# First attention on eight cores: each chunk's own logits enter the bank of scores as two TensorE products with halves of the identity

## The chip, the cores and the metric

One Trainium2 chip, all 8 cores. Each core holds one half of one of four batches and they exchange nothing. The time is device microseconds of the slowest core for one execution of the whole program. The engines are TensorE (PE in the profile, its weight loads PEld), the Vector engine (DVE), ScalarE (ACT), GpSimd (POOL) and SyncE (SP).

## The reference, cut to what matters

The program is two transformer layers, each an attention and a feed-forward part with rounded (FP4-like) weights. The change touches the first attention alone, a path attention with 32 heads of width 8 over 512 tokens:

```
Mw     = strict_lower(w w^T * beta);  rhs = strict_lower(w k^T * beta)
Bmat   = solve_triangular(Mw + I, rhs)
logits = (q k^T - incl(q w^T) Bmat) * 8**-0.5      # masked to i >= j
p      = softmax(logits);  o = p v
```

The kernel does not solve the triangular system. It cuts the 512 tokens into 64 chunks of 8. A first stage, the *sweep*, works inside all chunks at once; it gives the logits of every chunk with itself (the tile `lg`, 8 columns for each chunk, with the part above the diagonal set to -1e30) and the maps that carry keys over a chunk. A second stage, *path_attention*, then walks over the chunks in order and takes the keys before each chunk (`z`) through its map.

## The kernel before, in words

The 32 heads lie in two groups of 16 (NG = 2, index r), and 16 heads times 8 tokens fill the 128 partitions. The order of work in path_attention is a list of 128 entries, chunk 0 of group 0, chunk 0 of group 1, chunk 1 of group 0, and so on. Two entries with the same chunk number i are called a pair here. Every engine has its own instruction list, written by loops over the pairs; instructions wait for each other on semaphores alone.

For chunk i of group r:

- **TensorE, `scores`** (lines 796 to 821): two products of 64x64 with 8·i columns move the old keys on (`path_z<-keep_z,path_bdh`, line 811; lower half to lower half, upper to upper). Two more give the scores against them (`path_s<-keep_z,path_bdq`, line 819), and these cross: heads in the lower 64 partitions write the upper 64 rows of the bank and the other way round. The four products use the four 64x64 quarters of the array.
- **DVE, `largest`** (lines 906 to 918): copies the chunk's own 8 columns of `lg` into columns 8·i to 8·i+7 of the same bank (line 915), waits for that copy, then takes the negative maximum over all 8·(i+1) columns (line 917).
- **ACT** (line 895): exp of the bank with that maximum as bias, and its sum; ACT also copies the moved keys back (line 883, `keep_z<-path_z`).
- **TensorE, `turn`** (line 829): one pair later, transposes of 128x128 bring the probabilities to `path_t`; one for every 128 columns, so 2 in a pair up to chunk 15, then 4, 6 and 8.
- **DVE, `copy_turned`** (line 746): copies them to `keep_probT`; every fourth pair TensorE multiplies them with the values (`path_o`, line 846).

There are three banks of scores (`path_s`), so the scores of an entry wait for the exp of three entries before (`exp_done`). `scores` of both groups stand ahead of the values and of both turns in a pair. GpSimd builds the block-diagonal weights `path_bdh` and `path_bdq` for four chunks at a time (line 751), and between them it and DVE round the weights of the feed-forward part in steps that wait for one another (lines 145 to 165).

The cross of lower and upper half is also built into `lg`: the matrix `keep["pick"]`, which GpSimd lays out once in the first stage (line 339), places each own logit in the other half of the partitions.

Of the kernel before, what the change touches and what calls it, by code (L numbers as in the profile page):

```python
# [34 lines left out]
HALF = P // 2  # L35
HH8 = HG // 2
NG = H0 // HG
C = 8
# [206 lines left out]
def start(nc, a, keep):  # L245

    with ExitStack() as ctx:
        m = Names(nc, ctx, "start")
# [40 lines left out]
        with nc.Block() as block:  # L289
# [15 lines left out]
            def _(pool):  # L305
# [25 lines left out]
                place = Steps(pool, keep["placed"])  # L331
                place(nc.gpsimd.memset(quad[:], 0.0))
                heads = keep["same"][:].rearrange("p (h d) -> p h d", d=HD)[:, :, 0]
# [1 line left out]
                    place(nc.gpsimd.tensor_copy(quad[:, g, :, g * HG:(g + 1) * HG], middle(heads, TT)))  # L335
                place(nc.gpsimd.memset(keep["pick"][:], 0.0))
                for lo, hi in ((0, HALF), (HALF, P)):
                    other = HALF - lo
                    place(nc.gpsimd.tensor_copy(keep["pick"][lo:hi, other:other + HALF + C], keep["row_pick"][lo:hi, lo:hi + C]))
                    place(nc.gpsimd.tensor_copy(keep["same8"][lo:hi, :], keep["same"][lo:hi, lo:hi]))  # L340
                for lo, hi in ((0, HALF), (HALF, P)):
                    other = HALF - lo
# [326 lines left out]
def path_attention(nc, keep):  # L669
# [6 lines left out]
    with ExitStack() as ctx:  # L676
        m = Names(nc, ctx, "path")
        seen, lg, z = keep["seen"], keep["lg"], keep["z"]
# [9 lines left out]
        ps_s = [m.ps(f"s{r}", [P, 512]) for r in range(3)]  # L688
# [4 lines left out]
        bd_ready, z_done, z_copied, s_done, max_done, exp_done, t_done, pv_done = (m.sem(n) for n in (  # L693
            "bd_ready", "z_done", "z_copied", "s_done", "max_done", "exp_done", "t_done", "pv_done"))
        t_copied = [m.sem(f"t_copied{r}") for r in range(2)]
        own_read, own_in, oT_ready, rinv_ready, rd_ready, r_done, normed = (m.sem(n) for n in (
            "own_read", "own_in", "oT_ready", "rinv_ready", "rd_ready", "r_done", "normed"))
        weights_rounded = m.sem("weights_rounded")
        own_raw, own_copied, own_steps = m.sb("own_raw", [P, NG * OCH, QH, C]), m.sem("own_copied"), m.sem("own_steps")
        own_pool = m.sb("own_pool", [P, NG * OCH, QH, C])  # L700
# [6 lines left out]
        order = [(r, i) for i in range(NCH) for r in range(NG)]  # L707
# [15 lines left out]
        def size(i):  # L723
            return C * (i + 1)
# [4 lines left out]
        def moves_z(i):  # L729
            return 1 <= i < NCH - 1  # L730

        def z_before(n):
            return sum(moves_z(i) for _, i in order[:n])

        def scores_through(n):
            return sum(i >= 1 for _, i in order[:n + 1])

        def copy_turned(vec, n):
            r, i = order[n]
# [16 lines left out]
        with nc.Block() as block:  # L756
# [38 lines left out]
            def _(pe):  # L795
                def scores(n):
                    r, i = order[n]
                    if n == 0:
                        pe.wait_ge(first_ready, 2)
                    elif i % BCH == 0:  # L800
                        pe.wait_ge(bd_ready, 2 * bd_blocks.index((r, i // BCH)))
                    now = z[r][i % 2][:, 0:C * i]
                    if i == 1:
                        pe.wait_ge(keep["z_begun"], 2 * (r + 1))
                    if n and z_before(n - 1):

                        pe.wait_ge(z_copied, z_before(n - 1))
                    lower, upper = slice(0, HALF), slice(HALF, P)
                    if moves_z(i):
                        for rows in (lower, upper):  # L810
                            ins = nc.tensor.matmul(ps_z[n % 2][rows, 0:C * i], bdh[r][i // BCH % 2][rows, i % BCH, :], now[rows, :],  # L811
                                                   start=True, stop=True)
                        ins.then_inc(z_done, 1)
                    if n >= 3:

                        pe.wait_ge(exp_done, n - 2)
                    if i:
                        for rows, heads in ((upper, lower), (lower, upper)):
                            ins = nc.tensor.matmul(ps_s[n % 3][rows, 0:C * i], bdq[r][i // BCH % 2][heads, i % BCH, :], now[heads, :],  # L819
                                                   start=True, stop=True)  # L820
                        ins.then_inc(s_done, 1)

                def turn(n):
                    pe.wait_ge(exp_done, n + 1)
# [81 lines left out]
            def _(vec):  # L906
                def largest(n):

                    r, i = order[n]
                    col = r * NCH + i  # L910
                    if i:
                        vec.wait_ge(s_done, scores_through(n))
                    elif n >= 3:
                        vec.wait_ge(exp_done, n - 2)
                    nc.vector.tensor_copy(ps_s[n % 3][:, C * i:size(i)], lg[r][:, C * i:size(i)]).then_inc(own_in, 1)
                    vec.wait_ge(own_in, n + 1)
                    nc.vector.tensor_reduce(nmax[:, col:col + 1], ps_s[n % 3][:, 0:size(i)], AX_X, ALU.max,  # L917
                                            negate=True).then_inc(max_done, 1)

# [593 lines left out]
```

## Time and profile before

| | us |
|---|---|
| median of 2 runs (435.79 to 436.11) | 435.95 |
| the profiled execution | 427.29 |
| its span, slowest core (core 0) | 425.5 |
| spans of the 8 cores | 419.9 to 425.5 |
| path_attention in that span | 115.8 to about 264 |
| PE busy in the span | 344.3 (81%) |
| DVE busy in the span | 327.4 (77%) |

The profile is one execution on the slowest core, so durations are of that execution, which is 8.7 us shorter than the median of the runs. A product in float32 leaves two TensorE records, each with a weight load ahead of it; ends of TensorE records are modelled, so spacings of starts are read rather than durations. "PEclk" is the clock that TensorE was granted, 1.00 being 2.4 GHz and 0.50 being 1.2 GHz.

### The profile page before, as it was taken

How to read it: one execution, taken by the hardware profiler on the slowest of the kernel's cores; microseconds unless marked ns; L12 is line 12 of the kernel's file. 1: busy time of each engine (PE TensorE's matmuls, PEld its weight loads, DVE VectorE, ACT ScalarE, POOL GpSimd, SP SyncE). 2: the span in 40 equal slices, each digit the busy share in tenths (PEclk: the TensorE clock that was granted, in tenths of full speed). 3: DMA queues.
4: the chain of work that ended last, by engine and by line, in shares of the span. 5: the costliest groups of instructions: out<-in, count | busy, mean ns of one | idle time of the engine just before them, and what ended most of it. 6: DMA issues, size and time to landing. Idle time of an engine off the chain costs nothing. (4 is left out here: it accounts for less than half of the span.)

```text
span 425.5 us, 7887 instructions; the slowest of 8 cores (419.9 to 425.5 us)
## 1 busy us (share of the span) xinstructions
PE 344.3 (81%) x2804; PEld 197.2 (46%) x2804; DVE 327.4 (77%) x765; ACT 189.3 (44%) x546; POOL 161.2 (38%) x195
## 2 busy tenths in 40 slices
PE   1574686775699899999999998567779989998665
PEld 0222254442466556655555554433535445555433
DVE  3787299999887889988887789487656777866584
ACT  1275100003178678878876773032103466554120
POOL 6983246673379978775351470010010000000000
PEclk9995589999856999999999999659869999999878
DMA  6940000000000000000000000000000000000000
GB/s 143 262 163 0 3 0 0 0 0 2 0 3 2 2 4 2 3 2 2 4 3 2 2 2 2 0 2 0 2 0 0 0 2 1 2 0 2 0 2 13
DMA packets 3754, 6.69 MB, mean 16 GB/s; under 512 B 1611, under 2 KB 2635, under 8 KB 3499
## 3 DMA queue, kind: packets, MB, share of 16 engines
q1 hardware_dynamic: 3603, 5.92, 4.9%
q0 software_dynamic: 112, 0.26, 0.4%
q8 instruction: 23, 0.38, 0.4%
q14 instruction: 16, 0.13, 0.1%
HBM read 6.05 MB, written 0.13 MB: 15 GB/s over the span
## 5 line engine op out<-in xcount | busy, mean ns | idle before, releaser
L819 PE MATMUL path_s<-keep_z,path_bdq 64*64 64x8 f32 (+62 forms) x504 | 75.9, 413 | 1.9 <-ACT keep_prob L895 1.9
L811 PE MATMUL path_z<-keep_z,path_bdh 64*64 64x8 f32 (+61 forms) x496 | 70.2, 406 | 3.8 <-DVE path_bdq L751 3.8
L746 DVE COPY keep_probT<-path_t 128x128 f32<-128x128 f32 (+3 forms) x128 | 56.4, 482 | 14.3 <-PE path_t L829 14.2
L895 ACT ACTIVATE keep_prob<-path_s,path_nmax 128x8 f32<-128x8 f32 (+42 forms) x128 | 60.9, 478 | 12.7 <-DVE path_nmax L917 11.3
L917 DVE TENSOR_REDUCE path_nmax<-path_s 128x1 f32<-128x8 f32 (+42 forms) x128 | 54.8, 428 | 4.4
L883 ACT COPY keep_z<-path_z 128x8 f32<-128x8 f32 (+61 forms) x124 | 43.6, 369 | 21.6 <-PE path_z L811 19.2
L829 PE MATMUL path_t<-keep_ident,keep_prob 128*128 128x128 f32 x320 | 52.2, 295 | 0.7 <-DVE keep_probT L746 0.7
L829 PEld LDWEIGHTS path_t<-keep_ident,keep_prob 128*128 128x128 f32 x320 | 34.9, 146 | 23.4 <-issue 13.2
L635 PE MATMUL sweep_v<-keep_probT,keep_same 128*128 128x512 f32 (+7 forms) x64 | 30.1, 601 | 18.0 <-DVE keep_probT L568 18.0
L811 PEld LDWEIGHTS path_z<-keep_z,path_bdh 64*64 64x64 f32 x496 | 29.8, 149 | 26.7 <-issue 15.2
L751 POOL TENSOR_TENSOR path_bdh<-keep_seen,keep_same 128x256 f32<-128x256 f32 x31 | 26.7, 863 | 36.7 <-PE path_s L819 27.1
L819 PEld LDWEIGHTS path_s<-keep_z,path_bdq 64*64 64x64 f32 x504 | 29.3, 147 | 5.2 <-ACT keep_prob L895 4.0
L1341 POOL COPY att_wide<-att_rinv 128x256 f32<-128x256 f32 x8 | 3.2, 400 | 73.7 <-DVE att_rinv L1377 73.7
L618 POOL TENSOR_TENSOR sweep_kprod<-keep_moved,keep_w 128x64 f32<-128x64 f32 (+6 forms) x14 | 18.9, 1349 | 31.6 <-DVE keep_moved L590 17.0
L1322 ACT ACTIVATE att_prob<-att_s,att_nmax 128x512 f32<-128x512 f32 x32 | 21.7, 682 | 19.8 <-DVE att_nmax L1373 19.8
L751 POOL TENSOR_TENSOR path_bdq<-keep_seen,keep_same 128x256 f32<-128x256 f32 x31 | 27.2, 878 | 0.0
L605 ACT COPY keep_z<-keep_moved 128x512 f32<-128x512 f32 x4 | 4.1, 1132 | 51.2 <-DVE keep_moved L590 51.2
L895 ACT ACTIVATION_READ_ACCUMULATOR keep_prob<-path_s,path_nmax 128x1 f32 x128 | 25.1, 196 | 0.0
L846 PE MATMUL path_o<-keep_probT,keep_v 128*32 128x128 f32 (+3 forms) x640 | 24.3, 286 | 0.3 <-DVE keep_probT L746 0.3
L635 PEld LDWEIGHTS sweep_v<-keep_probT,keep_same 128*128 128x128 f32 x64 | 11.9, 224 | 26.7 <-DVE keep_probT L568 20.5
L1373 DVE TENSOR_REDUCE att_nmax<-att_s 128x2 f32<-128x1024 f32 x16 | 19.5, 1222 | 4.3 <-PE att_s L1237 4.2
L568 DVE TENSOR_TENSOR keep_probT<-keep_seen,keep_bw 128x576 f32<-128x576 f32 (+7 forms) x16 | 18.1, 1134 | 5.6 <-PEq L289 5.6
(238 smaller groups left out, 655.6 us busy)
## 6 DMA issues: line engine op xcount, KB each, us to landing
keep_wqkvT<-in_wqkvT SPq DMA_DIRECT2D x1, 1536.0 KB
keep_wg<-in_wg SPq DMA_DIRECT2D x1, 704.0 KB
start_qkvb<-in_qkvb SPq DMA_DIRECT2D x1, 512.0 KB, 7.8
keep_b_v<-in_b_v SPq DMA_DIRECT2D x1, 512.0 KB
keep_woT<-in_woT SPq DMA_DIRECT2D x1, 512.0 KB
start_wmod<-in_wmod SPq DMA_DIRECT2D x2, 192.0 KB, 7.5
start_wmod<-in_wmod SPq DMA_DIRECT2D x1, 384.0 KB, 7.5
keep_wd<-in_wd SPq DMA_DIRECT2D x1, 352.0 KB
```

Source lines behind the costliest of these rows:

```text
L635: ins = nc.tensor.matmul(ps_v[g][:, lo:c0 + BANK, :].rearrange("p c n -> p (c n)"), keep["same"][:], prod[g][:, lo:c0 + BANK, :].rearrange ...
L746: nc.vector.tensor_copy(probT[r][kb % 2][:, 0:j, i % BCH, :], ps_t[n % 2][:, 0:j * P].rearrange("p (j f) -> p j f", f=P))\
L751: return eng.tensor_tensor(dst[:].rearrange("p c (h d) -> p c h d", d=HD), src[:, :, k * BCH:(k + 1) * BCH].rearrange("p d c -> p c d").un ...
L811: ins = nc.tensor.matmul(ps_z[n % 2][rows, 0:C * i], bdh[r][i // BCH % 2][rows, i % BCH, :], now[rows, :], start=True, stop=True)
L819: ins = nc.tensor.matmul(ps_s[n % 3][rows, 0:C * i], bdq[r][i // BCH % 2][heads, i % BCH, :], now[heads, :], start=True, stop=True)
L829: ins = nc.tensor.transpose(ps_t[n % 2][:, j * P:(j + 1) * P], prob[r][i % BCH][:, j * P:(j + 1) * P], keep["ident"][:])
L846: ins = nc.tensor.matmul(ps_o[q0:q0 + QH * HD, (r * OCH + at) * QH * C:(r * OCH + at + BCH) * QH * C] .rearrange("p (c f) -> p c f", c=BCH ...
L883: nc.scalar.copy(z[r][(i + 1) % 2][:, 0:C * i], ps_z[n % 2][:, 0:C * i]).then_inc(z_copied, 1)
L895: nc.scalar.activation(prob[r][i % BCH][:, 0:size(i)], ps_s[n % 3][:, 0:size(i)], ACT.Exp, bias=nmax[:, col:col + 1], accum_out=rsum[:, co ...
L917: nc.vector.tensor_reduce(nmax[:, col:col + 1], ps_s[n % 3][:, 0:size(i)], AX_X, ALU.max, negate=True).then_inc(max_done, 1)
L1322: nc.scalar.activation(prob[n % 2][k][:], ps_s[n % 2][:, k, :], ACT.Exp, bias=nmax[:, n, k:k + 1], accum_out=rsum[:, n, k:k + 1]).then_inc ...
L1373: nc.vector.tensor_reduce(nmax[:, n, :], ps_s[n % 2][:], AX_X, ALU.max, negate=True).then_inc(max_done, 1)
```

## The change

The copy of the 8 own columns on DVE is taken out, with the semaphore `own_in`. In its place `scores` issues two more products into the same bank behind the score products: the 64x64 lower quarter block of the identity times the lower 64 rows of `lg`'s 8 columns, written to the upper rows, and the upper one written to the lower rows. `s_done` is now counted behind these, for chunk 0 too, which had no score products and no `s_done` before. Since the crossing is now done by these products, `pick` is laid out straight.

```diff
-                    other = HALF - lo
-                    place(nc.gpsimd.tensor_copy(keep["pick"][lo:hi, other:other + HALF + C], keep["row_pick"][lo:hi, lo:hi + C]))
+                    place(nc.gpsimd.tensor_copy(keep["pick"][lo:hi, lo:hi + C], keep["row_pick"][lo:hi, lo:hi + C]))
...
         def scores_through(n):
-            return sum(i >= 1 for _, i in order[:n + 1])
+            return n + 1
...
                         for rows, heads in ((upper, lower), (lower, upper)):
                             ins = nc.tensor.matmul(ps_s[n % 3][rows, 0:C * i], bdq[r][i // BCH % 2][heads, i % BCH, :], now[heads, :],
                                                    start=True, stop=True)
-                        ins.then_inc(s_done, 1)
+                    for rows, heads in ((upper, lower), (lower, upper)):
+                        ins = nc.tensor.matmul(ps_s[n % 3][rows, C * i:size(i)], keep["ident"][heads, heads],
+                                               lg[r][heads, C * i:size(i)], start=True, stop=True)
+                    ins.then_inc(s_done, 1)
...
-                    if i:
-                        vec.wait_ge(s_done, scores_through(n))
-                    elif n >= 3:
-                        vec.wait_ge(exp_done, n - 2)
-                    nc.vector.tensor_copy(ps_s[n % 3][:, C * i:size(i)], lg[r][:, C * i:size(i)]).then_inc(own_in, 1)
-                    vec.wait_ge(own_in, n + 1)
+                    vec.wait_ge(s_done, scores_through(n))
                     nc.vector.tensor_reduce(nmax[:, col:col + 1], ps_s[n % 3][:, 0:size(i)], AX_X, ALU.max,
                                             negate=True).then_inc(max_done, 1)
```

On TensorE one pair, that of chunk 3, stood like this before (from one turn to the next; x2 counts the products, 64x24 is the 24 columns of three chunks):

```order
L811 MATMUL path_z<-keep_z,path_bdh 64x24 x2
L819 MATMUL path_s<-keep_z,path_bdq 64x24 x2
L811 MATMUL path_z<-keep_z,path_bdh 64x24 x2
L819 MATMUL path_s<-keep_z,path_bdq 64x24 x2
L829 MATMUL path_t<-keep_ident,keep_prob 128x128 x2
```

And now:

```order
L810 MATMUL path_z<-keep_z,path_bdh 64x24 x2
L818 MATMUL path_s<-keep_z,path_bdq 64x24 x2
L821 MATMUL path_s<-keep_lg,keep_ident 64x8 x2
L810 MATMUL path_z<-keep_z,path_bdh 64x24 x2
L818 MATMUL path_s<-keep_z,path_bdq 64x24 x2
L821 MATMUL path_s<-keep_lg,keep_ident 64x8 x2
L831 MATMUL path_t<-keep_ident,keep_prob 128x128 x2
```

Two products of 8 columns stand behind the scores of each group, the second two directly ahead of the turns.

On DVE, the start of path_attention was (the number behind a name is a buffer; waits in brackets):

```order
L751 TENSOR_TENSOR path_bdq00<-keep_seen0,keep_same8 128x256
L915 COPY path_s0<-keep_lg0 128x8
L917 TENSOR_REDUCE path_nmax<-path_s0 128x1 [waits path_own_in]
L915 COPY path_s1<-keep_lg1 128x8
L917 TENSOR_REDUCE path_nmax<-path_s1 128x1 [waits path_own_in]
L915 COPY path_s2<-keep_lg0 128x8 [waits path_s_done]
L917 TENSOR_REDUCE path_nmax<-path_s2 128x1 [waits path_own_in]
```

It is now:

```order
L750 TENSOR_TENSOR path_bdq00<-keep_seen0,keep_same8 128x256
L914 TENSOR_REDUCE path_nmax<-path_s0 128x1 [waits path_s_done]
L914 TENSOR_REDUCE path_nmax<-path_s1 128x1 [waits path_s_done]
L914 TENSOR_REDUCE path_nmax<-path_s2 128x1 [waits path_s_done]
```

Every maximum now waits for TensorE, also the first two, which had needed nothing of it.

## Rows read from the trace of the kernel before

**Rows 1.** Stretches, core 0: length; busy PE, PEld, DVE, ACT, POOL (instructions); PEclk; DMA.
```profile
115.90:134.00 18.10, 18.00 (x248) 11.77 (x248) 14.69 (x79) 13.73 (x74) 14.50 (x18) 0.50 0.01 3
134.00:175.60 41.60, 39.73 (x576) 24.87 (x576) 35.85 (x137) 32.10 (x133) 35.37 (x39) 0.98 0.01 2
175.60:262.00 86.40, 85.74 (x1073) 48.11 (x1073) 73.66 (x184) 65.54 (x182) 41.25 (x50) 1.00 0.01 2
```

**Rows 2.** Timeline of PE, chunk 39: start, us, line, operation, shape, count.
```profile
187.58 0.48 PE L811 MATMUL path_z<-keep_z,path_bdh 64*64 64x312 f32 x2
187.60 0.48 PE L819 MATMUL path_s<-keep_z,path_bdq 64*64 64x312 f32 x2
187.90 0.43 PE L811 MATMUL path_z<-keep_z,path_bdh 64*64 64x312 f32 x2
...
188.79 0.87 PE L829 MATMUL path_t<-keep_ident,keep_prob 128*128 128x128 f32 x6
189.60 0.49 PE L811 MATMUL path_z<-keep_z,path_bdh 64*64 64x320 f32 x2
```

**Rows 3.** Waits from 175 to 262 us: who for whom, us, times, longest.
```profile
DVE keep_probT L746 <- PE path_t L829: 10.5, 9, 2.0
```

**Rows 4.** Timeline of DVE in the same pair.
```profile
186.43 0.17 DVE L915 COPY path_s<-keep_lg 128x8 f32<-128x8 f32 x1
...
188.56 0.16 DVE L915 COPY path_s<-keep_lg 128x8 f32<-128x8 f32 x1
188.75 0.49 DVE L917 TENSOR_REDUCE path_nmax<-path_s 128x1 f32<-128x320 f32 x1
```

**Rows 5.** Groups by line of the whole span: busy us, mean ns, idle before.
```profile
L915 DVE COPY path_s<-keep_lg 128x8 f32<-128x8 f32 x128 | 20.6, 161 | 2.0 <-PE path_s L819 1.0
```

**Rows 6.** Timeline of PE on core 6, at the stage's start.
```profile
116.60 0.23 PE L811 MATMUL path_z<-keep_z,path_bdh 64*64 64x8 f32 x2 [3.76 <-DVE path_bdq L751]
...
116.68 0.21 PE L811 MATMUL path_z<-keep_z,path_bdh 64*64 64x8 f32 x2
...
116.74 0.26 PE L811 MATMUL path_z<-keep_z,path_bdh 64*64 64x8 f32 x4
```

**Rows 7.** Stretch of core 6 at the stage's start (columns as in rows 1).
```profile
116.50:116.85 0.35, 0.25 (x12) 0.25 (x12) 0.32 (x4) 0.00 (x0) 0.35 (x1) 1.00 0.00 0
```

**Rows 8.** Timeline of PE on core 0, chunk 4, clock 0.50.
```profile
120.04 0.30 PE L811 MATMUL path_z<-keep_z,path_bdh 64*64 64x32 f32 x2
...
120.15 0.30 PE L811 MATMUL path_z<-keep_z,path_bdh 64*64 64x32 f32 x2
```

**Rows 9.** Waits from 134 to 175 us, core 0.
```profile
PEld path_s L819 <- ACT keep_prob L895: 3.6, 6, 1.1
```

**Rows 10.** Timeline of DVE at chunk 17.
```profile
141.52 0.68 DVE L147 TENSOR_REDUCE path_amax<-keep_wg 88x32 f32<-88x512 f32 x1 [1.21 <-POOL keep_wg L165]
```

**Rows 11.** Timeline of PE, core 4, chunk 14, clock 0.50.
```profile
135.95 0.45 PE L811 MATMUL path_z<-keep_z,path_bdh 64*64 64x112 f32 x2
...
137.53 0.47 PE L811 MATMUL path_z<-keep_z,path_bdh 64*64 64x120 f32 x2
```

**Rows 12.** Timeline of PE, core 0, chunk 14, clock 1.00.
```profile
136.11 0.31 PE L811 MATMUL path_z<-keep_z,path_bdh 64*64 64x112 f32 x2
...
136.35 0.26 PE L811 MATMUL path_z<-keep_z,path_bdh 64*64 64x112 f32 x2
...
136.45 0.26 PE L811 MATMUL path_z<-keep_z,path_bdh 64*64 64x112 f32 x2
...
137.02 0.32 PE L811 MATMUL path_z<-keep_z,path_bdh 64*64 64x120 f32 x2
```

**Rows 13.** Stretches of core 7 (columns as in rows 1).
```profile
116.00:126.00 10.00, 10.00 (x147) 6.70 (x148) 8.36 (x44) 7.66 (x46) 7.06 (x9) 0.50 0.01 3
...
140.00:143.00 3.00, 3.00 (x40) 1.87 (x37) 2.44 (x10) 2.44 (x13) 3.00 (x4) 0.56 0.03 5
```

More of the change, by code:

```diff
@@ L695, in path_attention @@
         t_copied = [m.sem(f"t_copied{r}") for r in range(2)]
-        own_read, own_in, oT_ready, rinv_ready, rd_ready, r_done, normed = (m.sem(n) for n in (
-            "own_read", "own_in", "oT_ready", "rinv_ready", "rd_ready", "r_done", "normed"))
+        own_read, oT_ready, rinv_ready, rd_ready, r_done, normed = (m.sem(n) for n in (
+            "own_read", "oT_ready", "rinv_ready", "rd_ready", "r_done", "normed"))
         weights_rounded = m.sem("weights_rounded")
```

## The prediction, made before the changed kernel was run

> **What bounds the kernel now.** I read the stretches first, to see which engine is full where [rows 1]. From 115.9 to 134.0 us (chunks 1 to 13) PE is busy for 18.00 of 18.10 us, at a clock of 0.50. From 175.6 to 262 (chunks 34 to 63) it is busy for 85.74 of 86.40 us, at 1.00. Between them (chunks 14 to 33) it leaves 1.9 us of 41.6. Since the ends of PE's records are modelled, a full row alone proves little. So I read starts in the timeline next [rows 2]: products start in rounds of four, the two of path_z and the two of path_s within 0.02 us, then the next four 0.26 to 0.32 us later. The pair of chunk 39 is four such rounds, six transposes from 188.79, and the next pair at 189.60, 2.02 us in all. Last I read who waits for whom behind 175 us: DVE waits 10.5 us for PE's transposes [rows 3]. The reader should see that PE sets the pace in the first and the last stretch and the others follow. DVE is near it, though: in that pair its copies stand 2.13 us apart, against PE's 2.02 [rows 4]; it catches up at every fourth pair, where it waits for PE.
>
> **What is taken away.** On DVE 128 copies of 161 ns, 20.6 us busy [rows 5]. A maximum starts 0.19 us after its copy [rows 4], so DVE loses 0.19 us in each chunk, 24.3 us over 128. Where PE sets the pace this only lengthens DVE's waits for PE. The layout of pick costs GpSimd the same instructions; I put that at nothing.
>
> **What is added.** 128 times two products, each two records with two weight loads, 512 records in all. The two products of a chunk use two different quarters, so they run beside each other and count as two rounds. They use the quarters of path_s, and so hold back the next path_s product and, behind the second chunk of the pair, the transposes.
>
> A round of 8 columns at full clock is on record on core 6: starts at 116.60, 116.68, 116.74, so 0.06 us once it runs [rows 6]; the clock there was still 1.00 [rows 7]. At clock 0.50 a round of 32 columns takes 0.11 us (120.04 to 120.15) [rows 8]; I take the same for 8 columns. In the first chunk of a pair both rounds come before the next path_s can start: 0.12 us. In the second, the first of them takes the place in which the last score round would have drained, which leaves one round and a rest below 0.01: 0.06 us. So a pair grows by 0.18 us at full clock and by 0.22 + 0.12 = 0.34 us at half.
>
> The Trainium skill, page "TensorEngine Tiling (Array Packing)", section "Performance Considerations", speaks against such products: a product with one column lasts as long as one with about 60, so a small dimension should not be given a product of its own. Rows agree in kind: 112 columns take 0.10 us a round at full clock (136.35 to 136.45) [rows 12], 8 columns 0.06. By the page's 60 cycles (25 ns at 2.4 GHz, an estimate) the 256 rounds would cost 6.4 us in all, and the time would come out near 444; my sum goes by the rounds of the rows.
>
> **The sum.**
> - Chunks 34 to 63, 30 pairs at full clock with PE setting the pace: 30 × 0.18 = 5.4 us. Bounds: nothing, if the free quarters hide it all, and 30 × 0.24 = 7.2 us, if every round counts.
> - Chunks 1 to 13 at half clock: 13 × 0.34 = 4.4 us. Chunk 0 adds four rounds of 0.11 ahead of everything, 0.4 us, which DVE's copies had done while PE was idle. Together 4.8 us; bounds 0 and 13 × 0.44 + 0.4 = 6.1 us.
> - Chunks 14 to 33: 20 × 0.18 = 3.6 us on PE. Here PE also waits 3.6 us for exp [rows 9], which waits for DVE's maximum, and DVE is relieved of 40 × 0.19 = 7.6 us. One such wait begins elsewhere: DVE stands 1.21 us behind GpSimd's rounding [rows 10] and takes PE with it. I take 2.3 of the 3.6 us as saved, the share without GpSimd's, which leaves +1.3 us. Bounds: 0 and 3.6.
> - The clock. The first stretch ran at 0.50 on core 0, which stands at 0.98 from 134 us on [rows 1] and so at 1.00 in chunk 14, at 136.11 [rows 12]. Core 7 too had no gap on PE, and its clock rose only shortly before 143 us, since the mean from 140 to 143 is 0.56 [rows 13]. On either core the clock rose only after the products had grown long. [...] How much later no row shows; I choose six pairs. Chunk 14 takes 1.58 us at half clock (core 4) [rows 11] and 0.91 at full [rows 12]; with 0.34 in place of 0.18 that is 0.83 us for each pair, 5.0 us in all. About 1 us of it falls into the wait for GpSimd. So +4.0 us. Bounds: 0, and 16 pairs or 13 us.
>
> 5.4 + 4.8 + 1.3 + 4.0 = **+15.5 us**. The profiled execution was 427.29 us (span 425.5 and 1.8 around it) and would become 442.8. It lies 8.7 us below the median of the runs, 435.95; the same 15.5 us on the median give **451.5 us**, 3.6% more.
>
> **The rivals.**
> *The free quarters hide it* (not slower by 2%). If the own products run while path_z of the next chunk streams and the weight loads are pulled ahead, only the stall of chunk 0, the four rounds that stand directly ahead of turns and the saved DVE waits remain. For: the four quarters do start independently, path_s 0.02 us behind path_z [rows 2]. Against: path_s and path_z have the same columns, so the quarters of path_s have nothing to spare. Price: half of 5.4 + 4.8, less 2.3, without the clock: +3 to +6 us, 439 to 442. It decides as soon as a round costs under half of 0.06 us.
>
> *The clock stays at half far into the stage.* The Trainium skill, page "TensorE: Matmul & The Clock Gate", Part 1, says that the throttled state is the default and that activity releases it. For: core 7 ran 27 us of this stage at 0.50 although PE had no gap [rows 13]. Against: products keep growing, and from chunk 16 a pair has four transposes in place of two. With 10 to 16 late pairs the term is 8 to 13 us in place of 4: 456 to 461, and a little more where the six-transpose pairs are reached.
>
> *DVE is the true pace* (faster). Its copies are 2.13 us apart in a pair in which PE needs 2.02 [rows 2, 4]. If PE's full rows are only modelled and PE is really held by DVE, 0.38 us a pair comes off; 30 + 13 pairs give 16 us, with 2.3 us of the middle and PE's own 0.18 us paid in its shadow: about 418 to 420. It decides when DVE's work in a pair exceeds PE's over four pairs. Against: DVE waits 10.5 us for PE in the last stretch [rows 3], so over four pairs it does not.
>
> **How the numbers follow.** A measurement of this kernel tells about 2% from no change, that is 427.2 to 444.7 us. The forecast, PE paying by rounds and the clock up to ten pairs late, 445 to 456: 0.60. The clock later than that, 456 to 465: 0.17. Hidden, 437 to 444: 0.15. DVE the pace: 0.05. The rest, 0.03, I put on a stall that I don't see, slower too. So slower 0.80, same 0.14 (hidden, nearly all of it), faster 0.06. The range 442 to 463 holds the forecast, most of the late clock and the top of hidden, 0.8 together; the forecast's own is 445 to 456.
>
> **What would show it.** Right: the pair of chunk 39 takes 2.20 us in place of 2.02, with two rounds of 8 columns between score rounds and one more ahead of the transposes; DVE's waits for path_t grow; the pair of chunk 14 still runs at half clock and takes 1.92 us; the clock rises six pairs later, near chunk 20. The middle is right if PE's wait for exp falls from 3.6 to about 1.3 us. Wrong: if pairs 34 to 63 keep their length (hidden), if they get shorter (DVE), or if the clock rises at chunk 14 as before (the term of 4 us falls away: 447.5).

## The result, and the profile after

| | before | after |
|---|---|---|
| median of the runs, us | 428.13 (10 runs, 425.27 to 436.19) | 435.54 (11 runs, 432.2 to 444.79) |
| profiled execution, us | 427.29 | 435.02 |
| its span, slowest core | 425.5 (core 0) | 433.2 (core 3) |
| path_attention, chunk 1 to chunk 63, core 0 | 141.67 | 150.67 |

The ratio is 1.0172, with a 95% interval of 1.0128 to 1.0216. The kernel became slower, by about 7.4 us (1.7%) and not by 15.5; since the interval reaches past 1.02, it stays open whether that is more or less than 2%. The program has a faster and a slower state: the ratio compares runs of the faster one, the medians hold both, and the two runs shown ahead of the prediction (435.95) were of the slower one. Ten runs of the same kernel have the median 428.13.

First the page of the changed kernel: its head, the busy time of each engine, and three of its groups.

```profile
span 433.2 us, 8782 instructions; the slowest of 8 cores (426.7 to 433.2 us)
...
PE 355.4 (82%) x3316; PEld 221.3 (51%) x3316; DVE 315.6 (73%) x637; ACT 189.8 (44%) x546; POOL 161.2 (37%) x195
...
L745 DVE COPY keep_probT<-path_t 128x128 f32<-128x128 f32 (+3 forms) x128 | 57.1, 487 | 23.7 <-PE path_t L831 22.9
...
L914 DVE TENSOR_REDUCE path_nmax<-path_s 128x1 f32<-128x8 f32 (+42 forms) x128 | 54.1, 426 | 18.8 <-PE path_s L821 14.9
...
L821 PE MATMUL path_s<-keep_lg,keep_ident 64*64 64x8 f32 x512 | 33.6, 199 | 3.8 <-DVE path_bdq L750 3.8
```

The 128 copies of [rows 5] are gone and the 512 new records stand there. DVE, which was busy for 327.4 us, is busy for 315.6 and now stands idle for 18.8 us ahead of its maxima and 23.7 us ahead of its copies of the transposes, 14.9 and 22.9 us of it for PE.

Next the stretches of core 0 (columns as in rows 1), cut where the first product of path_z of chunks 14 and 34 starts, and the first of path_s of chunk 63, which has no path_z; the first begins with the stage's first product. After:

```profile
115.65:140.75 25.10, 25.08 (x394) 19.12 (x394) 14.00 (x58) 16.22 (x83) 18.27 (x22) 0.50 0.01 3
140.75:179.44 38.69, 38.69 (x702) 30.53 (x701) 29.61 (x90) 30.83 (x123) 31.64 (x36) 0.93 0.01 3
179.44:266.32 86.88, 86.88 (x1283) 57.24 (x1282) 65.32 (x118) 62.14 (x175) 41.26 (x50) 1.00 0.01 2
```

Before, with the same cuts (those of [rows 1] lie at other chunks: 134.0 us, taken there for the end of chunk 13, is where its pair starts):

```profile
115.93:136.11 20.18, 20.11 (x282) 13.21 (x283) 16.05 (x86) 15.70 (x83) 16.58 (x21) 0.52 0.01 2
136.11:175.59 39.48, 37.61 (x541) 23.43 (x540) 34.45 (x130) 30.12 (x123) 33.26 (x36) 1.00 0.01 2
175.59:257.60 82.01, 82.01 (x1052) 46.13 (x1051) 69.55 (x176) 63.01 (x175) 41.25 (x50) 1.00 0.01 2
```

Here is the whole result: chunks 1 to 13 grew by 4.92 us, chunks 34 to 63 by 4.87, and the middle between them, chunks 14 to 33, shrank by 0.79. I call these three the early stretch, the middle and the late stretch.

The pair of chunk 39 in the timeline of PE, to be laid beside [rows 2]:

```profile
191.89 0.48 PE L810 MATMUL path_z<-keep_z,path_bdh 64*64 64x312 f32 x2
...
192.46 0.43 PE L810 MATMUL path_z<-keep_z,path_bdh 64*64 64x312 f32 x2
192.48 0.23 PE L821 MATMUL path_s<-keep_lg,keep_ident 64*64 64x8 f32 x4
192.56 0.46 PE L818 MATMUL path_s<-keep_z,path_bdq 64*64 64x312 f32 x2
192.73 0.43 PE L810 MATMUL path_z<-keep_z,path_bdh 64*64 64x312 f32 x2
192.86 0.43 PE L818 MATMUL path_s<-keep_z,path_bdq 64*64 64x312 f32 x2
193.12 0.23 PE L821 MATMUL path_s<-keep_lg,keep_ident 64*64 64x8 f32 x4
193.28 0.88 PE L831 MATMUL path_t<-keep_ident,keep_prob 128*128 128x128 f32 x6
194.09 0.49 PE L810 MATMUL path_z<-keep_z,path_bdh 64*64 64x320 f32 x2
```

From 191.89 to 194.09 it takes 2.20 us, where it took 2.02. The path_s product of the pair's second chunk now starts 0.10 us behind the path_z product that it used to run beside (192.46 and 192.56), and four more records stand ahead of the transposes.

The waits of the middle (134 to 176 us), core 0:

```profile
ACT keep_z L885 <- PE path_z L810: 6.7, 10, 1.6
DVE keep_probT L745 <- PE path_t L831: 5.2, 5, 1.4
...
DVE path_nmax L914 <- PE path_s L821: 3.8, 11, 0.5
...
ACT keep_prob L897 <- DVE path_nmax L914: 0.6, 2, 0.3
```

And those of the late stretch (179 to 266 us):

```profile
DVE keep_probT L745 <- PE path_t L831: 13.8, 8, 2.3
...
DVE path_nmax L914 <- PE path_s L821: 6.4, 32, 0.3
```

In the middle, the wait of path_s for exp [rows 9] is no longer on the list. Everybody waits for PE there, as in the late stretch, where DVE's wait of 10.5 us [rows 3] became 13.8 and a second one of 6.4 joined it.

Last the clock, a stretch of core 4 and one of core 7 (columns as in rows 1):

```profile
138.00:140.00 2.00, 2.00 (x54) 1.45 (x48) 1.38 (x7) 1.42 (x8) 1.92 (x2) 1.00 0.00 0
```

```profile
140.00:147.50 7.50, 7.50 (x114) 6.25 (x106) 4.38 (x15) 5.22 (x24) 6.05 (x7) 0.50 0.01 2
```

Core 4 has full clock from 138 us on, core 7 still half up to 147.5. On cores 4 and 5 the clock rose while the pair of chunk 13 ran, as early as on most cores before; on cores 0, 1, 3 and 6 in that of chunk 16, on cores 2 and 7 in that of chunk 18. The stage took 148.0 to 148.1, 150.4 to 150.7 and 152.3 us on these three sets of cores.

The stage starts at 115.0 us in the mean over the cores, before and after, so the new layout of `pick` costs nothing that can be seen. What lies behind the stage takes 164.3 us in the mean, and took 165.8 before. In the experiments below it takes 164.2 to 166.8, in no order that goes with their edits, and on single cores 161.5 to 168.9. The slowest core's difference therefore reads: 9.0 us more in the stage, 0.35 from where its stage starts (116.28 on core 3 against 115.93 on core 0), 1.6 less behind it, together the 7.7 by which the spans differ.

### The profile page after: what moved, and what is told of

Same layout as the page of the kernel before. It is cut to its first block and busy times, and to the rows that moved or that the text cites. A ratio compares the mean times of both kernels' runs of the same rounds, so it can differ in the third digit from the quotient of the medians.

```text
span 433.2 us, 8782 instructions; the slowest of 8 cores (426.7 to 433.2 us)
## 1 busy us (share of the span) xinstructions
PE 355.4 (82%) x3316; PEld 221.3 (51%) x3316; DVE 315.6 (73%) x637; ACT 189.8 (44%) x546; POOL 161.2 (37%) x195
## 5 line engine op out<-in xcount | busy, mean ns | idle before, releaser
L818 PE MATMUL path_s<-keep_z,path_bdq 64*64 64x8 f32 (+62 forms) x504 | 82.2, 423 | 0.0
L745 DVE COPY keep_probT<-path_t 128x128 f32<-128x128 f32 (+3 forms) x128 | 57.1, 487 | 23.7 <-PE path_t L831 22.9
L810 PE MATMUL path_z<-keep_z,path_bdh 64*64 64x8 f32 (+61 forms) x496 | 71.7, 413 | 0.0
L914 DVE TENSOR_REDUCE path_nmax<-path_s 128x1 f32<-128x8 f32 (+42 forms) x128 | 54.1, 426 | 18.8 <-PE path_s L821 14.9
L885 ACT COPY keep_z<-path_z 128x8 f32<-128x8 f32 (+61 forms) x124 | 45.5, 371 | 36.2 <-PE path_z L810 32.9
L821 PEld LDWEIGHTS path_s<-keep_lg,keep_ident 64*64 64x64 f32 x512 | 38.4, 157 | 16.8 <-issue 9.3
L810 PEld LDWEIGHTS path_z<-keep_z,path_bdh 64*64 64x64 f32 x496 | 30.8, 153 | 23.2 <-issue 18.0
L821 PE MATMUL path_s<-keep_lg,keep_ident 64*64 64x8 f32 x512 | 33.6, 199 | 3.8 <-DVE path_bdq L750 3.8
L897 ACT ACTIVATION_READ_ACCUMULATOR keep_prob<-path_s,path_nmax 128x1 f32 x128 | 26.1, 204 | 0.0
```

The costliest lines, as they stand in the source:

```text
L745: nc.vector.tensor_copy(probT[r][kb % 2][:, 0:j, i % BCH, :], ps_t[n % 2][:, 0:j * P].rearrange("p (j f) -> p j f", f=P))\
L821: ins = nc.tensor.matmul(ps_s[n % 3][rows, C * i:size(i)], keep["ident"][heads, heads], lg[r][heads, C * i:size(i)], start=True, stop=True)
L885: nc.scalar.copy(z[r][(i + 1) % 2][:, 0:C * i], ps_z[n % 2][:, 0:C * i]).then_inc(z_copied, 1)
L897: nc.scalar.activation(prob[r][i % BCH][:, 0:size(i)], ps_s[n % 3][:, 0:size(i)], ACT.Exp, bias=nmax[:, col:col + 1], accum_out=rsum[:, co ...
```

## The experiments

Two theories on the middle were open. **A**: the copies on DVE held PE there, far more than I had counted, and taking them away gave this back. **B**: the middle is pinned by GpSimd's rounding, which DVE waits for [rows 10]; whatever comes earlier falls into that wait. For the two ends the question was whether each pays its own products. All stretches are cut as above. Six kernels use a copy of `lg` with its halves exchanged (`swapped`), made by four DMAs while the stage begins, so that chunks with copies and chunks with products can stand side by side.

**Own logits left out, score products 8 columns wider** (`e1_no_own`). Against the changed kernel (chunk 0 too now has such products, of 8 columns):

```diff
-                            ins = nc.tensor.matmul(ps_s[n % 3][rows, 0:C * i], bdq[r][i // BCH % 2][heads, i % BCH, :], now[heads, :],
-                                                   start=True, stop=True)
-                    for rows, heads in ((upper, lower), (lower, upper)):
-                        ins = nc.tensor.matmul(ps_s[n % 3][rows, C * i:size(i)], keep["ident"][heads, heads],
-                                               lg[r][heads, C * i:size(i)], start=True, stop=True)
+                        ins = nc.tensor.matmul(ps_s[n % 3][rows, 0:size(i)], bdq[r][i // BCH % 2][heads, i % BCH, :],
+                                               z[r][i % 2][heads, 0:size(i)], start=True, stop=True)
```

> Neither copy nor products: the 8 own columns are filled by making each score product 8 columns wider, so the own logits are left out of the result. This frees DVE as the change does and adds to TensorE only 8 streamed columns a round, about 0.03 us a pair. Stage length here is from the first product of chunk 1 to the first of chunk 63, 141.7 us before and 150.7 us with the change. Theory A (in chunks 14 to 33 DVE's copies held TensorE for about 6 us, and their removal gave all of it back): the middle shrinks from 39.5 to about 34, the stage to about 137 us, the time to about 0.99 of before. Theory B (the middle is pinned by GpSimd's rounding, and what the change added there was hidden behind that): the middle stays at 39 to 40, the stage at 141.7 to 143.5 us, the time at 1.00.

Measured: 423.85 us, ratio 0.9942 (0.9909 to 0.9974). A's sign came out, its size did not. On core 5 the middle took 35.29 us, 4.2 less than before; the late stretch took 82.48, a little more than before. In the profiled execution six of the cores were granted only 0.95 after the clock rose (core 0: 84.63 us for the late stretch), so only cores 4 and 5 are read. Core 4, on which the clock rose in the pair of chunk 12, took 37.52 us for the middle: DVE waits 2.40 us for the rounding there, and on core 5 not at all.

```profile
135.12:170.41 35.29, 35.29 (x541) 22.78 (x540) 28.97 (x90) 29.55 (x123) 32.61 (x36) 0.96 0.01 3
170.41:252.89 82.48, 82.48 (x1051) 46.52 (x1050) 64.97 (x118) 61.86 (x175) 41.29 (x50) 1.00 0.01 2
```

**Products and copies, both** (`e2_both`). The changed kernel's products, and DVE's copies kept; they overwrite what the products wrote:

```diff
+                    if by_product(r, i):                       # here: always
+                        for rows, heads in ((upper, lower), (lower, upper)):
+                            ins = nc.tensor.matmul(ps_s[n % 3][rows, C * i:size(i)], keep["ident"][heads, heads],
+                                                   lg[r][heads, C * i:size(i)], start=True, stop=True)
```

> Products and copies both: TensorE does the own products of the change, and DVE still copies over them behind them, so nothing is taken from DVE. Theory A: the first and last stretch grow as with the change (25 and 87 us in place of 20 and 82), and the middle, without the relief, is longer than with the change by 3 to 6 us; stage 153 to 157 us, ratio 1.025 to 1.035. Theory B: the relief did not matter, the stage is as with the change, 150 to 152 us, ratio 1.017.

Measured: 438.22 us, ratio 1.0249 (1.0185 to 1.0314). With the copies back the middle takes 38.31 us on core 1, on which the clock rose in the pair of chunk 13:

```profile
139.58:177.89 38.31, 37.96 (x702) 29.07 (x701) 33.89 (x130) 30.90 (x123) 31.95 (x36) 1.00 0.01 3
```

In the changed kernel a core on which it rose in the same pair (core 4) takes 36.81. So the copies cost PE 1.5 us there even when PE has the products to do as well. For A or B this run says little: the interval holds A's lower end and B's 1.017 lies below it, but the stage, 151.3 us in the mean, lies within B's 150 to 152, and 1.5 us is half of the least that A expected.

**Products in chunks 14 to 33 only, and in 15 to 25 only** (`e3_middle`, `e4_short_middle`). All other chunks are copied as before:

```diff
+        def by_product(r, i):
+            return 14 <= i < 34          # e4: 15 <= i < 26
...
+                    if not by_product(r, i):
+                        nc.vector.tensor_copy(ps_s[n % 3][:, C * i:size(i)], lg[r][:, C * i:size(i)]).then_inc(own_in, 1)
```

> Own products only for chunks 14 to 33, copies in all others (the products read a second copy of the own logits with the halves swapped, made by four DMAs at the start of the stage). Theory A: the ends are as before (20.2 and 82.0 us), the middle has no waits and 20 times 0.18 us more on TensorE, about 36.8 us, so the stage is about 139 us and the ratio about 0.994. Theory B: the middle is 39 to 41 us, the stage 141.5 to 143 us, ratio 1.00.

> Own products only for chunks 15 to 25, where TensorE's long waits lay before; copies in all others. Theory A: the middle loses its 6 us of waits and pays 11 times 0.18 us, about 35.5 us; stage about 137.7 us, ratio about 0.991, faster than before and than products in the whole middle. Theory B: stage 141.5 to 143 us, ratio 1.00.

Measured: 425.62 us, ratio 0.9967 (0.9932 to 1.0002), and 425.64 us, ratio 0.9967 (0.994 to 0.9993). The first interval just holds 1, the second ends just below it. The middle of `e3_middle` on core 0 takes 37.78 us with 3.6 us of products in it (20 pairs at 0.18), against 39.48, so about 5.3 us of waits are gone. That the gain in time is smaller than expected has two reasons: on two cores (2 and 6) the clock rose 24 and 28 us after the stage's start, on the others 20 to 23.5, and their stage was 141.85 and 142.53 us long against 140.0 to 140.2; and one wait is still there:

```profile
134.31:172.09 37.78, 37.02 (x701) 28.71 (x701) 29.88 (x90) 30.18 (x123) 33.23 (x37) 1.00 0.01 3
```

```profile
139.66 0.68 DVE L147 TENSOR_REDUCE path_amax<-keep_wg 88x32 f32<-88x512 f32 x1 [1.49 <-POOL keep_wg L165]
```

That is the wait of [rows 10], 1.49 us here. `e4_short_middle` is no faster than `e3_middle`, against what A expected: its middle takes 38.0 to 38.9 us and not 35.5, since the pair of chunk 18 still takes 2.46 us on core 0, and that of chunk 33, where the copies stand again, takes 3.81 (before 3.07). So both theories hold a part of the middle, and the next runs part them.

**The early stretch alone, the late stretch alone** (`e5_early`, `e6_late`): `by_product` is `i < 14` in the one and `i >= 34` in the other.

> The own logits come by products in chunks 0 to 13 only; from chunk 14 on the Vector engine copies them as before. Theory A (each pair pays its own products, the clock's rise moves by a pair or two, and the middle has waits into which a later start falls): chunks 1 to 13 take 25.1 us in place of 20.2; GpSimd's rounding is no longer waited for in the middle, since that comes 5 us later, so chunks 14 to 33 take 37.5 to 39.5 us with the copies' own waits still there; chunks 34 to 63 take 82.0. Stage 145 to 147 us in place of 141.7, ratio 1.008 to 1.013. Theory B (the prediction's: thin products hold the clock back by six pairs, and that is paid): the rise comes at chunk 19 or later, chunks 14 to 33 take 43 us, stage 150, ratio 1.02.

> The own logits come by products from chunk 34 on only; before that the Vector engine copies them as before. Theory A (rounds of 8 columns on the path, 0.17 us a pair): chunks 1 to 33 as before (59.6 us), chunks 34 to 63 86.9 us in place of 82.0, stage 146.6, ratio 1.010 to 1.013. Rival (the last stretch is partly held by the Vector engine's copies, as its 2.13 us per pair against 2.02 let one think): the growth is less than 4 us.

Measured: 431.03 us, ratio 1.0113 (1.0053 to 1.0174), and 430.65 us, ratio 1.0104 (1.0055 to 1.0153). The stretches of `e5_early`, core 1:

```profile
114.44:139.50 25.06, 25.04 (x394) 19.12 (x395) 14.01 (x58) 16.19 (x83) 18.26 (x22) 0.50 0.06 13
139.50:178.21 38.71, 38.16 (x542) 23.86 (x541) 33.89 (x130) 30.39 (x123) 31.58 (x35) 0.94 0.01 2
178.21:260.20 81.99, 81.99 (x1051) 46.10 (x1050) 69.53 (x176) 62.99 (x175) 41.22 (x50) 1.00 0.01 2
```

The early stretch pays its 4.9 us in full. The middle, with every copy in place and the clock rising in the pairs of chunks 16 and 17, is nevertheless 0.8 us shorter than before: DVE's wait for GpSimd's rounding is not on this core's list of waits at all, since the chunk comes 5 us later. The 43 us for the middle in the second theory of `e5_early`, with the clock six pairs late, came on no core (38.7 to 39.5). In `e6_late` the early stretch and the middle stay together 59.6 us on core 1 and the late stretch takes 86.90:

```profile
174.55:261.45 86.90, 86.90 (x1283) 57.29 (x1283) 65.32 (x118) 62.37 (x176) 41.32 (x50) 1.00 0.01 2
```

The three parts add up: 1.13% and 1.04% more for the ends, 0.33% less for the middle make 1.84%, and the whole change measures 1.72%.

**No copies and no products** (`e7_no_copies`). Own logits are left out; the banks are zeroed once:

```diff
+                for bank in ps_s:
+                    nc.vector.memset(bank[:], 0.0).then_inc(own_in, 1)
...
-                    nc.vector.tensor_copy(ps_s[n % 3][:, C * i:size(i)], lg[r][:, C * i:size(i)]).then_inc(own_in, 1)
-                    vec.wait_ge(own_in, n + 1)
```

> The own logits are left out altogether: neither copy nor product, the three banks of scores are zeroed once at the start and the maximum and the exponential read those zeros in their place. All else stands as before. Theory A (the copies hold PE only in the middle, where it loses about 6.4 us, 1.2 to 1.7 of it to GpSimd's rounding): chunks 1 to 13 20.2 us, chunks 14 to 33 34 to 35 us in place of 39.5, chunks 34 to 63 82.0; stage 136.5 to 137.5, ratio 0.986 to 0.990. Theory B (the middle is pinned by GpSimd's rounding): chunks 14 to 33 at least 38 us, ratio 0.997. If the copies hold PE in the last stretch too, chunks 34 to 63 fall under 81 us.

Measured: 422.08 us, ratio 0.9939 (0.9902 to 0.9976), less than I expected. Core 1, on which the clock rose in the pair of chunk 15:

```profile
136.07:171.31 35.24, 35.21 (x541) 22.69 (x540) 29.03 (x90) 29.25 (x123) 32.81 (x36) 0.96 0.01 3
171.31:253.09 81.78, 81.78 (x1052) 45.94 (x1051) 64.68 (x118) 61.82 (x175) 41.33 (x50) 1.00 0.01 2
```

The middle is 4.2 us shorter than before, the late stretch 0.2. Core 3, on which the clock rose in the pair of chunk 13 as on core 0 before, is 3.9 us shorter in the middle:

```profile
135.53:171.07 35.54, 34.47 (x541) 22.21 (x540) 28.88 (x90) 28.95 (x123) 33.09 (x36) 1.00 0.01 3
```

On the other six cores the middle takes 37.4 to 37.7 us, only 1.7 to 2.1 less. So the copies held PE in the middle, and little elsewhere: of the late stretch the pair of chunk 37 alone is shorter (4.04 us for 4.27), and in the early one those of chunks 1, 8 and 9 are, by 0.4 us together. Removing all 128 for nothing would give 2.6 us (0.61%), and that is about the most the change could have gained. The expectation of 34 to 35 us forgot that other things still hold PE there. DVE waits for the rounding, 0.38 us on core 1, 1.74 on core 3 and 2.57 on core 4, where the clock rose in the pair of chunk 12; on core 0, where it rose in that of chunk 17, a small step of the rounding (line 149) takes DVE 1.69 us, where it took 0.33 before.

**Products in the middle for the second group only** (`e8_middle_one_group`): `by_product` is `14 <= i < 34 and r == 1`.

> The own logits come by products in chunks 14 to 33 of the second group only, by copies everywhere else. Theory A (half the price on PE, about 0.09 us a pair or 1.8 us, against half the relief of the Vector engine, 3.8 us): chunks 14 to 33 take 37.0 to 38.2 us in place of 39.5, about as with both groups (37.7), stage 139.3 to 140.5, ratio 0.993 to 0.997. Rival (half the relief leaves the Vector engine behind PE): chunks 14 to 33 stay above 39 us, ratio 1.00.

Measured: 426.17 us, ratio 1.0002 (0.9969 to 1.0036): no gain. Where the clock rose in the pair of chunk 13 (cores 0 and 3) the middle takes 38.0 us, as A expected; on six cores it rose in the pairs of chunks 17 and 18 and the middle took 39.2 to 40.0. A gain of 1.5 us in the middle is of the size that the scatter of the clock's rise takes back.

**The rounding on DVE two chunks later, alone and with the products of the middle** (`e9_round_later`, `e10_middle_round_later`):

```diff
-        vector_rounds_at = {NG * (BCH + 3 * BCH * k + d): SPLIT_STEPS * k + step
+        vector_rounds_at = {NG * (BCH + 3 * BCH * k + d + 2 * (k == 1 and d < 7)): SPLIT_STEPS * k + step
```

> The kernel before, with four steps of the second weight's rounding on the Vector engine two chunks later (chunks 18 to 21 in place of 16 to 19), so that the first of them no longer stands behind GpSimd's last step of the first weight. Theory A (GpSimd's rounding costs PE 1.2 to 2 us in the middle, and the changed kernel lost this wait because it came there 5 us later): no wait of the absolute maximum for GpSimd is left, chunks 14 to 33 take 37.5 to 38.3 us in place of 39.5 on cores whose clock rises by pair 13, stage 139.5 to 140.5, ratio 0.994 to 0.998. Rival (the wait only moves: the Vector engine is late anyway, and what it loses there it would lose to its copies): chunks 14 to 33 stay at 39.0 to 39.5 us, ratio 1.00.

> Own logits by products in chunks 14 to 33 of both groups, and the second weight's rounding two chunks later on the Vector engine. Theory A: both waits of the middle are gone, PE goes through chunks 14 to 33 without a wait as it does in the changed kernel on the cores whose clock rose at pair 13, in 36.3 to 37.0 us in place of 39.5; stage 138.3 to 139.3, ratio 0.990 to 0.994: the fastest of all versions that compute everything. Rival (the rounding's wait only moves): chunks 14 to 33 take 37.7 us as with the products alone, ratio 0.997.

Measured: 427.07 us, ratio 0.9973 (0.9936 to 1.0011), and 426.85 us, ratio 0.9971 (0.9938 to 1.0004). On core 1 of `e9_round_later` the maximum of the rounding starts without a wait and the middle takes 38.07 us, 1.4 less than before with all copies in place. In `e10_middle_round_later` PE goes through the middle without a gap (37.78 of 37.78 us on core 4), but the clock rose in the pairs of chunks 15 to 17 on all eight cores, so the expected 36.3 to 37.0 us were reached on none. Neither can be told from the kernel before.

```profile
140.70 0.67 DVE L147 TENSOR_REDUCE path_amax<-keep_wg 88x32 f32<-88x512 f32 x1
```

```profile
133.11:171.18 38.07, 37.00 (x542) 23.17 (x541) 34.17 (x130) 30.32 (x123) 33.22 (x36) 1.00 0.01 3
```

```profile
135.79:173.57 37.78, 37.78 (x701) 29.69 (x700) 29.33 (x90) 30.57 (x123) 32.89 (x36) 0.96 0.01 3
```

The stage's length, as the mean over the eight cores of the profiled execution, against what the median of the timed runs says (the ratio less one, times 427 us):

| kernel | stage, us | against 141.8 | by the ratio |
|---|---|---|---|
| changed kernel | 150.4 | +8.5 | +7.3 |
| products and copies | 151.3 | +9.5 | +10.6 |
| early alone | 145.9 | +4.0 | +4.8 |
| late alone | 146.7 | +4.9 | +4.4 |
| middle alone | 140.6 | -1.3 | -1.4 |
| chunks 15 to 25 alone | 140.5 | -1.3 | -1.4 |
| one group in the middle | 141.6 | -0.2 | +0.1 |
| no copies, no products | 138.6 | -3.2 | -2.6 |
| rounding later | 140.7 | -1.1 | -1.2 |
| middle, rounding later | 141.1 | -0.8 | -1.2 |

`e1_no_own` is left out, since six of its cores ran at 0.95. The two columns agree within 1.2 us, so the time of all these kernels is made in this stage, and what the stage behind it does differently from run to run averages out.

## Why the prediction was wrong, step by step

**The late stretch: right.** 30 pairs at 0.18 us were to cost 5.4 us. Up to chunk 63 the stretch holds 29, and it grew by 4.87 us, by 4.9 in `e6_late`: every pair pays 0.18 to 0.19 us but that of chunk 37, which became shorter (4.00 us for 4.27) as it did without copies. The pair of chunk 39 was to take 2.20 us and takes 2.20.

**The early stretch: right.** 13 pairs and chunk 0 were to cost 4.8 us. On core 0 they cost 4.92, of which 0.7 us belong to the later clock (core 4, with the clock on time, takes 24.40 us, 4.2 more than before). A pair was to pay 0.34 us: that of chunk 2 pays 0.41 (1.587 us in `e5_early`, 1.18 before), that of chunk 12 0.33 (1.800 and 1.466). That of chunk 9, which multiplies with the values, pays 0.01; part of it had been a wait that the copies caused, since without them it takes 2.51 us for 2.63.

The Trainium skill, page "TensorEngine Tiling (Array Packing)", section "Performance Considerations", says that a product with one column has the latency of one with 60, and advises against taking a tiling factor from a dimension that is already small; that this speaks against a product for 8 columns is the prediction's reading of it. The trace agrees with the first: at half clock two rounds of 8 columns take as long as two of 24, 0.21 us. By the page's figure the 256 rounds would make 6.4 us at full clock, the estimate from that page in the prediction; the two ends alone cost 9.8, about half of it at half clock.

**The middle: this is the step that failed.** The prediction says of chunks 14 to 33 that PE waits 3.6 us for exp [rows 9], that 2.3 of these would be saved (3.6 less GpSimd's 1.21 is 2.4) and that +1.3 us remains. Measured on core 4 of the changed kernel, where the clock rose in the pair of chunk 13 as it had on core 0 before, these chunks take 36.81 us, without a wait, as PE is busy for 36.81 of them:

```profile
138.59:175.40 36.81, 36.81 (x701) 28.69 (x701) 29.92 (x90) 30.22 (x123) 32.30 (x37) 1.00 0.01 3
```

Take off the 20 pairs' own products and the length of PE's own work before is left. What a pair pays where nobody waits is read at chunk 22. After, it starts at 155.67 and the next pair at 157.19, 1.52 us:

```profile
155.67 0.37 PE L810 MATMUL path_z<-keep_z,path_bdh 64*64 64x176 f32 x2
...
157.19 0.37 PE L810 MATMUL path_z<-keep_z,path_bdh 64*64 64x184 f32 x2
```

and before it started at 151.39, the next at 152.73, 1.34 us:

```profile
151.39 0.37 PE L811 MATMUL path_z<-keep_z,path_bdh 64*64 64x176 f32 x2
...
152.73 0.37 PE L811 MATMUL path_z<-keep_z,path_bdh 64*64 64x184 f32 x2
```

With 0.18 us for each of 20 pairs, 36.81 - 3.6 = 33.2 us, and the middle before took 39.48: **PE lost about 6.3 us there, not 3.6.** The line of [rows 9] was one of several in the answer of the waits. The largest of those for exp that the sum left out is that of the transposes, which is 0.6 us in the changed kernel:

```profile
PEld path_t L829 <- ACT keep_prob L895: 3.1, 12, 0.4
```

Such lines can't simply be added. Another one, `PE path_s L819 <- ACT keep_prob L895: 1.9, 3, 0.9`, tells of products whose weight loads stand in [rows 9] already; at 143.18 us both are there, the product and its weight load:

```profile
143.18 0.46 PE L819 MATMUL path_s<-keep_z,path_bdq 64*64 64x144 f32 x4 [0.87 <-ACT keep_prob L895]
```

```profile
143.18 0.19 PEld L819 LDWEIGHTS path_s<-keep_z,path_bdq 64*64 64x64 f32 x4 [1.14 <-ACT keep_prob L895]
```

The second half of the error is that GpSimd's share was held to stay. The distances from one pair's start to the next part the two causes; all four columns are of cores on which the clock rose in the pair of chunk 13, and the changed kernel's own products are taken off:

| pair, us | before, core 0 | changed, core 4, less 0.18 a pair | no copies, core 3 | rounding later, core 1 |
|---|---|---|---|---|
| chunk 18 | 2.65 | 1.33 | 2.79 | 1.24 |
| chunk 21 | 3.66 | 2.73 | 2.75 | 3.60 |
| chunk 25 | 3.95 | 2.85 | 3.23 | 3.93 |
| whole middle | 39.48 | 33.2 | 35.54 | 38.07 |

The long pair of chunk 18 was GpSimd's: it shrinks when the rounding comes later and stays when the copies go. Those of chunks 21 and 25 shrink when the copies go, and hardly when the rounding comes later. The whole middle gives 3.9 us for the copies (`e7_no_copies`) and 1.4 us for the rounding (`e9_round_later`), together 5.3 of the 6.3. No run takes away both without adding products, so the last 1.0 us stays open. The changed kernel lost the first because the copies went. That it lost the second because the early stretch delays this place by 5 us fits `e5_early`, where the early stretch alone had this effect; on core 0 of the changed kernel DVE's maximum of the rounding starts without any wait, on core 4 a wait of 0.48 us is left and PE's pair is short all the same. So the term is 3.6 for the products less about 6.3, -2.7 us in place of +1.3. (With 1.9 us of the later clock, which lie in this stretch on core 0, that is the -0.8 of the rows.)

**The clock: the price of a late pair was right, their number was not.** A late pair was to cost 0.83 us, and the pair of chunk 14 at half clock to take 1.92 us. It takes 1.91 on core 0:

```profile
140.75 0.45 PE L810 MATMUL path_z<-keep_z,path_bdh 64*64 64x112 f32 x2
...
142.66 0.46 PE L810 MATMUL path_z<-keep_z,path_bdh 64*64 64x120 f32 x2
```

Core 0, on which the clock rose three pairs later than on core 4, needs 2.6 us more up to chunk 34 (25.10 + 38.69 against 24.40 + 36.81), 0.86 us a pair. But the clock was late by none, three or five pairs and not by six: 2.3 us in the mean over the cores (150.4 against 148.05 on cores 4 and 5) where the sum has 4.0. Six pairs was a choice, and the prediction said so; the profile of before would have given a better one. There, too, the clock rose in the pairs of chunks 12 to 17, and on core 4, where it rose in that of chunk 15, the stage was as long as on core 0, 141.69 and 141.67 us: two late pairs fell into the waits of the middle and cost nothing. That the small products put the rise off, by six pairs or at all, is shown by no run. In the kernel before and the six whose chunks 1 to 13 are the same (`e3_middle`, `e4_short_middle`, `e6_late`, `e8_middle_one_group`, `e9_round_later`, `e10_middle_round_later`) it came in the pairs of chunks 12 to 18, in the mean over the cores of a run 13.5 to 16.4; in the three with early products (the changed kernel, `e2_both`, `e5_early`) in those of chunks 13 to 18, in the mean 14.8 to 16.3. What the changed kernel did differ in is that it had no waits left in the middle into which a late pair could fall.

**The base.** The profiled execution with the sum gave 442.8 us, and it became 435.02. The further 8.7 us up to 451.5 came from putting the sum on a median of two runs that stood 7.8 us above that of ten. So of the 16.0 us between 451.5 and the measured 435.54 about half is the base, and the other half the sum, 15.5 us where the two profiled executions differ by 7.7.

Summed up on core 0: late 4.87 for 5.4, early 4.2 for 4.8, middle -2.7 for +1.3, clock 2.6 for 4.0; together 9.0 for 15.5. The middle's 4.0 us are the larger part of the sum's error of 6.5.

**The rivals.** "The free quarters hide it" had the price in time (+3 to +6 us) nearest to what came, but not by its mechanism: in the late stretch all pairs but one pay the 0.18 us in full, so nothing is hidden. That its price was near is luck. "DVE is the true pace" was rightly refused for the late stretch: without any copies it falls by 0.2 us only (`e7_no_copies`). For some pairs of the middle (those of chunks 21 and 25 above) it was true, and there it should have been a term of its own. "The clock stays at half far into the stage" came on no core.

## What to carry to other kernels

Where several engines take turns in holding one another, don't take one line of the waits, or the sum of several, as what an engine loses: measure the distances from start to start and lay them beside those of a stretch of like work in which nobody waits; the difference is all that relief can give back, and a delay ahead of such a stretch falls into it first. Work that moves from an engine with slack to the engine that sets the pace costs its full time there, in each stretch in which that engine is the pace, however small its tiles are. And a median of two runs is a weak base: put the sum on the profiled execution and on the median apart, and let the range hold both.

## What the runs showed of the hardware that I had not expected

A round of products with 8 columns is as dear as one with three times as many: in the changed kernel on core 0, clock at 0.50, with no path_z beside them, two rounds of 24 columns take 0.21 us (119.91 to 120.12 us, chunk 3), and two rounds of 8 take 0.21 us too (115.89 to 116.10, chunk 0 of the second group). At full clock the first path_s product behind the two rounds of a chunk's own logits comes 0.10 us behind the path_z product that it used to start beside (192.46 and 192.56 us).

Products on different quarters don't start in the order of the program: in the pair of chunk 39, path_s of the second chunk starts at 192.56 us, ahead of that chunk's second path_z round at 192.73, though both path_z products stand ahead of it in the program.

The clock's rise from 0.50 to 1.00 scatters over the cores of one run by five pairs (chunks 13 to 18 in the changed kernel, 12 to 17 before) with identical work and PE all but full until it comes (25.08 of 25.10 us in the early stretch of core 0). In `e1_no_own` six cores were granted 0.95 after the rise and two 1.00, and the late stretch took 84.6 and 82.5 us on them.
